# Second attention's sums of weights: turned, inverted and spread by VectorE in 32 by 32 blocks in place of a matrix product, a logarithm and an exponential

### What does this kernel compute?

```
def _L2_conv_ref(x, Wq, bq, Wk, bk, Wv, bv, gamma):      # N_HEADS = 8
    xp = jnp.pad(x, ((0, 0), (p, p), (p, p), (0, 0)), mode='reflect')
    q = _to_heads(_conv1x1(x, Wq, bq), N_HEADS)
    k = _to_heads(_conv1x1(xp, Wk, bk), N_HEADS)
    v = _to_heads(_conv1x1(xp, Wv, bv), N_HEADS)
    energy = jnp.einsum('bhdq,bhdk->bhqk', q, k)
    attn = jax.nn.softmax(energy, axis=-1)
    out = jnp.einsum('bhdk,bhqk->bhdq', v, attn)
    return gamma * out + x
...
def _forward(x, ...):                                     # the fourth layer
    x = x + _afno(_ln(x, n1_g, n1_b), afno_w1, afno_b1, afno_w2, afno_b2)
```

### Which lines change?

The sums are no longer spread by a matrix product and no longer inverted through a logarithm and an exponential. VectorE does both, in three steps for two phases at a time (nine groups k = 0 to 8; the last two are single phases): it turns all 32 x 32 blocks of the phases' columns of `r_o` into `r_stk` (`turn_sums`), after which the sums of a block stand in one column; it inverts these columns alone, 16 of them for two phases (`invert_sums`); and it turns them back with each inverse repeated 32 times (the second half of `invert_sums`), after which the inverse stands in all 32 rows of its strip. The first seven groups begin when VectorE has done its last maxima; the turn of group k+1 stands ahead of the inversion of group k.

The product with the inverse is made by GpSimd for groups 0 to 5 (semaphore `og0`) and by VectorE for groups 6, 7 and 8 (`normalised2`, semaphore `og`). TensorE loses the eight products `denominator(4, i)`. ScalarE loses `normalise(4, ...)`. `heads2` waits for four products of GpSimd for the first image, and for all six and VectorE's three for the second. TensorE's order becomes `heads2` 0, 1, 2, `centre` of tile 0, `heads2` 3, and then the remaining centres and variances as before. In `key_affine`, later on, two waits on two semaphores become one wait on one.

```
-            def denominator(layer, i):
-                mm(ps[:, den_bank(layer, i), :], dens, og(i) if layer == 3 else o4(i)).then_inc(sem("den"), 1)
+            def denominator(i):
+                mm(ps[:, den_bank(i), :], dens, og(i)).then_inc(sem("den"), 1)
 
             def heads2(t):
                 img, qh = t // 2, t % 2
-                pe.wait_ge(sem("og"), 4 * img + 4)
+                pe.wait_ge(sem("og0"), 2 * NT + (4 if img == 0 else 6))
+                if img:
+                    pe.wait_ge(sem("og"), 3)
+                if t == 3:
+                    pe.wait_ge(sem("accev2"), PH)
...
-            pe.wait_ge(sem("accev2"), PH)
-
-            for i in range(2 * NT):
-                denominator(4, i)
-            for t in range(NT):
-                heads2(t)
-            norm(1, lambda t: xt[:, tile(t)], "x3_ready")
+            def x3_tile(t):
+                return xt[:, tile(t)]
+
+            pe.wait_ge(sem("exp2"), 2 * PERIODS)
+            heads2(0)
+            heads2(1)
+            heads2(2)
+            centre(1, 0, x3_tile, "x3_ready")
+            heads2(3)
+            for t in range(1, NT):
+                centre(1, t, x3_tile, "x3_ready")
+                variance(1, t - 1)
+            variance(1, NT - 1)
...
-            normalise(4, range(2 * NT))
             norm(1)
...
-            def normalised(layer, items):
-                for i in items:
-                    dve.wait_ge(sem("rec"), 2 * NT * (layer - 3) + i + 1)
-                    v.tensor_tensor(o4(i), o4(i), rec(layer, i), ALU.mult)\
-                        .then_inc(sem("og"), 1)
+            def turn_sums(k, m, n):
+
+                dve.wait_ge(sem("accev2"), m + n)
+                v.transpose(sums_turned(k)[:, 0:256 * n], r_o[:, 256 * m:256 * (m + n)]).then_inc(sem("sums_t"), 1)
+
+            def invert_sums(k, m, n):
+                dve.wait_ge(sem("sums_t"), k + 1)
+                v.reciprocal(inverse_sums(m, n), sums_turned(k)[:, 0:256 * n].rearrange("p (j c) -> p j c", c=32)[:, :, HD]).then_inc(sem("sums_i"), 1)
+                dve.wait_ge(sem("sums_i"), k + 1)
+                v.transpose(spread_sums(m, n).rearrange("p (j c) -> p j c", c=32),
+                            inverse_sums(m, n).unsqueeze(2).to_broadcast([C, 8 * n, 32])).then_inc(sem("rec"), 1)
+
+            def normalised2(k, m, n):
+                dve.wait_ge(sem("rec"), 2 * NT + k + 1)
+                o = r_o[:, 256 * m:256 * (m + n)]
+                v.tensor_tensor(o, o, spread_sums(m, n), ALU.mult).then_inc(sem("og"), 1)
...
-            normalised(4, range(2 * NT))
+            turn_sums(0, 0, 2)
+            for k in range(7):
+                if k < 6:
+                    turn_sums(k + 1, 2 * k + 2, 2)
+                invert_sums(k, 2 * k, 2)
+            turn_sums(7, 14, 1)
+            normalised2(6, 12, 2)
+            invert_sums(7, 14, 1)
+            normalised2(7, 14, 1)
+            turn_sums(8, 15, 1)
+            invert_sums(8, 15, 1)
+            normalised2(8, 15, 1)
             for t in range(NT):
                 dve.wait_ge(sem("hb"), NT + t + 1)
...
             g.tensor_scalar(lkbn, vv("lkbc"), float(TOK), None, ALU.mult).then_inc(sem("kpre"), 1)
+            for k in range(6):
+                pool.wait_ge(sem("rec"), 2 * NT + k + 1)
+                g.tensor_tensor(o4(k), o4(k), spread_sums(2 * k, 2), ALU.mult).then_inc(sem("og0"), 1)
+            pool.wait_ge(sem("og0"), 2 * NT + 6)
             pool.wait_ge(sem("kpre"), 5)
             pool.wait_ge(sem("in_w3"), 16)
             g.tensor_tensor(kg1, mlg, ww(r_tab, W3A, "lkg"), ALU.mult).then_inc(sem("kpre"), 1)
```

More of the change, by code:

```diff
@@ L339, in piece, with rec @@
             return region[:, column:column + TILE]
-        def rec(layer, i):
-            return piece(r_stk, 8192 + TILE * (i % 4) if i < 4 or layer == 3 else 4096 + TILE * (i - 4))
+        def rec(i):
+            return piece(r_stk, 8192 + TILE * (i % 4))
         def og(i):
@@ L391, in out_bank, with den_bank, sums_turned, inverse_sums @@
             return 1 + 2 * img
-        def den_bank(layer, i):
-            return 7 if layer == 3 and i < 4 else i
+        def den_bank(i):
+            return 7 if i < 4 else i
+        def sums_turned(i):
+            return piece(r_stk, TILE * (i % 2))
+        def inverse_sums(m, n):
+            return r_stk[:, 1024 + 8 * m:1024 + 8 * (m + n)]
+        def spread_sums(m, n):
+            return r_stk[:, 4096 + 256 * m:4096 + 256 * (m + n)]
         x3n = r_o[:, 0:2048]
@@ L675, in l0_job @@
                         pe.wait_ge(sem("yg"), 1)
-                    denominator(3, i)
+                    denominator(i)
                 elif s in BC:
@@ L741, in _ @@
             pe.wait_ge(sem("acc0"), acn[-1])
-            denominator(3, 4)
-            denominator(3, 5)
+            denominator(4)
+            denominator(5)
             pe.wait_ge(sem("kd"), len(PE_TAPS))
@@ L755, in _ @@
                 last.then_inc(sem("conv"), 1)
-            denominator(3, 6)
+            denominator(6)
             pe.wait_ge(sem("sig"), NT)
-            denominator(3, 7)
+            denominator(7)
             pe.wait_ge(sem("in_w2"), 16)
@@ L1117, in _ @@
         def _(act):
[L1118 to L1126, removed]
             def square(k, t):
@@ L1205, in job0 @@
                     act.wait_ge(sem("den"), i + 1)
-                    nc.scalar.activation(rec(3, i), ps[:, 7, :], ACT.Ln).then_inc(sem("lnd"), 1)
+                    nc.scalar.activation(rec(i), ps[:, 7, :], ACT.Ln).then_inc(sem("lnd"), 1)
                 elif j in BC:
@@ L1228, in rest0 @@
                     act.wait_ge(sem("lnd"), i + 1)
-                    nc.scalar.activation(rec(3, i), rec(3, i), ACT.Exp, scale=-1.0).then_inc(sem("rec"), 1)
+                    nc.scalar.activation(rec(i), rec(i), ACT.Exp, scale=-1.0).then_inc(sem("rec"), 1)
             act.wait_ge(sem("zeros"), 2)
@@ L1279, in _ @@
                 act.wait_ge(sem("den"), i + 1)
-                nc.scalar.activation(rec(3, i), ps[:, i, :], ACT.Ln).then_inc(sem("lnd"), 1)
+                nc.scalar.activation(rec(i), ps[:, i, :], ACT.Ln).then_inc(sem("lnd"), 1)
                 act.wait_ge(sem("lnd"), i + 1)
-                nc.scalar.activation(rec(3, i), rec(3, i), ACT.Exp, scale=-1.0).then_inc(sem("rec"), 1)
+                nc.scalar.activation(rec(i), rec(i), ACT.Exp, scale=-1.0).then_inc(sem("rec"), 1)
             for t in range(2):
@@ L1680, in key_affine @@
                 dve.wait_ge(sem("kv"), img + 1)
[L1681 to L1684, removed]
+                v.tensor_copy(sums[:, img:img + 1], ps[:, sum_bank(img), C:C + 1]).then_inc(sem("kvs"), 1)
+                v.tensor_tensor(kvx[:, img, :], ps[:, sum_bank(img), 0:C], kg1, ALU.mult).then_inc(sem("kvs"), 1)
+                dve.wait_ge(sem("kvs"), 2 * img + 2)
                 v.scalar_tensor_tensor(kvt[:, img, :], kg2, sums[:, img:img + 1], kvx[:, img, :], ALU.mult, ALU.add).then_inc(sem("kvt"), 1)
@@ L1790, in normalised0 @@
                 pool.wait_ge(sem("rec"), i + 1)
-                g.tensor_tensor(og(i), og(i), rec(3, i), ALU.mult).then_inc(sem("og0"), 1)
+                g.tensor_tensor(og(i), og(i), rec(i), ALU.mult).then_inc(sem("og0"), 1)
             def residual0(t):
```

### Where does the old version spend its time?

The page is one execution under the profiler, slowest core; times in us unless marked ns, Lnnn a source line. Parts: engine busy times, 40 slices in busy tenths (PEclk is TensorE's granted clock), DMA queues, the critical chain, the costliest instruction groups (busy, mean ns, idle before and its releaser), DMA issues.

```text
span 528.1 us, 10669 instructions
## 1 busy us (share of the span) xinstructions
PE 497.2 (94%) x4158; PEld 276.1 (52%) x4158; DVE 375.3 (71%) x717; ACT 357.0 (68%) x687; POOL 128.3 (24%) x104
## 2 busy tenths in 40 slices
PE   5899999999999999899899999999999989788997
PEld 2576676665343433343333433334584466655785
DVE  1566765567768999688799999933546655948996
ACT  2788888988434888576688877898465626437442
POOL 4010000121643899991215000000072000000000
PEclk9999999999999999999999999999999999989999
DMA  8900000000004300005350000005000000000011
GB/s 273 410 10 2 1 3 1 2 2 2 0 0 69 53 1 2 1 2 85 62 95 2 1 2 2 1 1 210 0 2 1 2 1 2 0 0 1 0 42 40
DMA packets 5522, 18.31 MB, mean 35 GB/s; under 512 B 1632, under 2 KB 1760, under 8 KB 5088
## 3 DMA queue, kind: packets, MB, share of 16 engines
q1 hardware_dynamic: 5472, 17.63, 11.8%
HBM read 11.86 MB, written 1.05 MB: 24 GB/s over the span
## 4 chain that ended last, share of the span: by engine, by line
PE 70%; POOL 12%; ACT 6%; DVE 5%; SPq 3%; issue 2%; DMA 1%; POOLq 0%; ACTq 0%; DVEq 0%
PE ps L459 61%; PE ps L615 7%; POOL r_tab L1860 4%; POOL x L1862 4%; SPq L515 3%; POOL stkr L1811 1%; POOL stk3r L1811 1%; PE ps L805 1%; ACT r_p L1135 1%; ACT r_p L1137 1%; DVE r_p L1666 1%; DVE hidlo L1750 1%; ACT r_p L1321 1%; DMA xt<-in_xT 1%; DVE r_prt L1670 1%
## 5 line engine op out<-in xcount | busy, mean ns | idle before, releaser
L1477 DVE TENSOR_REDUCE mx<-ps 128x2 f32<-128x1024 f32 x128 | 154.9, 1222 | 18.9 <-PE ps L459 17.7
L1321 ACT ACTIVATE r_p<-ps 128x512 f32<-128x512 f32 x256 | 140.4, 598 | 41.1 <-PE ps L459 36.9
L459 PE MATMUL ps<-r_p,r_v 128*32 128x256 f32 (+3 forms) x1344 | 93.7, 364 | 0.7 <-ACT r_o L1325 0.5
L459 PE MATMUL ps<-stkr 48*128 48x512 f32 (+1 forms) x384 | 85.6, 452 | 4.2 <-DMA stkr<-nhi 1.8
L1547 DVE CUSTOM_DVE_ANT_0 r_p<-ps,r_tab 128x209 f32<-128x209 f32 (+1 forms) x128 | 45.0, 401 | 31.6 <-PE ps L459 31.6
L459 PEld LDWEIGHTS ps<-stkr 48*128 48x128 f32 (+1 forms) x384 | 35.4, 184 | 53.2 <-ACT r_p L1321 23.8
L1163 ACT ACTIVATE r_p<-r_p,mx 128x209 f32<-128x209 f32 (+1 forms) x128 | 57.4, 486 | 7.0 <-DVE mx L1547 6.6
L459 PEld LDWEIGHTS ps<-r_p,r_v 128*32 128x32 f32 (+3 forms) x1344 | 28.1, 108 | 49.3 <-ACT r_p L1321 23.1
L615 PE MATMUL ps<-cst,r_p 128*95 128x128 f32 (+2 forms) x320 | 43.8, 276 | 1.5 <-ACT r_p L1171 1.0
L615 PEld LDWEIGHTS ps<-cst,r_p 128*95 128x95 f32 (+2 forms) x320 | 35.9, 148 | 17.7 <-issue 8.5
L1171 ACT ACTIVATE r_p<-ps 95x512 f32<-95x512 f32 (+2 forms) x48 | 28.2, 588 | 9.0 <-PE ps L615 8.8
(11 more groups left out here) (209 smaller groups left out, 795.8 us busy)
## 6 DMA issues: line engine op xcount, KB each, us to landing
r_tab<-in_tab SPq DMA_DIRECT2D x4, 836.0 KB, 13.3
r_tab<-in_w SPq DMA_DIRECT2D x1, 2688.0 KB, 9.9
stkr<-nhi SPq DMA_DIRECT2D x32, 64.0 KB, 2.4
cst<-in_cst SPq DMA_DIRECT2D x1, 1252.5 KB, 18.1
r_tab<-in_tab SPq DMA_DIRECT2D x2, 532.0 KB, 6.4
r_tab<-in_tab SPq DMA_DIRECT2D x1, 1064.0 KB, 9.9
xt<-in_xT SPq DMA_DIRECT2D x4, 256.0 KB, 6.5
stkr<-nlo SPq DMA_DIRECT2D x16, 64.0 KB, 2.3
```

The lines of the kernel that those rows point to most:

```text
L459: return nc.tensor.matmul(out, lhsT, rhs, start=start, stop=stop, **kw)
L1321: nc.scalar.activation(pa2[:, u % 12, :], ps[:, l2_bank(u), :], ACT.Exp).then_inc(sem("exp2"), 1)
L1477: v.tensor_reduce(mx[:, o:o + 2], ps[:, bank:bank + 2, :], AXIS.X, ALU.max).then_inc(sem("p1" if i % 8 < 7 else "p8"), 1)
```

### How long did it take before?

| | us |
|---|---|
| device time, median of 3 runs | 530.53 |
| lowest and highest run | 529.90, 534.08 |
| span of the profiled execution, first to last instruction | 528.1 |
| TensorE busy | 497.2 |
| VectorE busy | 375.3 |
| ScalarE busy | 357.0 |
| GpSimd busy | 128.3 |

### What was predicted before the run?

The path from 360.25 to 385.57 us, TensorE's products then the layer norm, was taken to count in full; ending it at 378.1 gains 7.5 us, so 530.53 - 7.5 = 523.0 us, range 521.2 to 527.0.

### Did it help?

The kernel now needs 1.0% less time.

The changed kernel's median is 526.79 us over 11 runs (524.43 to 535.9), beside 533.3 us over 11 runs of the kernel before (529.01 to 542.07). These medians take in disturbed runs; the ratio leaves them out: 0.990, 95% interval 0.9873 to 0.9926. So the change saves 1.0% or 5.3 us (3.9 to 6.7) of 530.53 us. The profiled execution of the changed kernel took 527.81 us, its span 526.0 against 528.1 before: 2.1 us less, where 7.5 were forecast.

A forecast was written before the change was run, and what follows sets the result against it.

The forecast's parts named there:

- The local sum: End of second attention to layer norm's last offset: ends at 378.1 instead of 385.57, gain 7.5 us.
- The wait in front of tile 2: TensorE, `heads2` tile 2: starts 0.8 us after TensorE is free, because VectorE's new work ends at 364.37.
- TensorE's steps behind tile 2: `heads2` at 1.7 us and `centre` at 0.86 us each, bringing the layer norm's logarithms at 370.67.
- Reciprocal dear: Rival: VectorE's reciprocals of 16 numbers take 0.292 us, about 1.0 us less gain, 524.0 us; chance 0.22.
- The turn at half rate: Rival: VectorE's turns take 1.285 us, tile 2 starts 9.5 us later, kernel slower at 532.5 us; chance 0.09.
- the threshold: VectorE's turns: the gain is gone at 1.16 us per turn.
- GpSimd and VectorE in each other's way: Rival: GpSimd's products hold up VectorE; in full 530.6 us, small 524.0; chance 0.12 for full or half, 0.1 small.
- What follows is shifted as a whole: Everything after the layer norm's last offset, Fourier part onward, just moves earlier, so the span goes from 528.1 to 520.6 us.
- lost further on: Rival: the time won returns as a later wait, for instance at GpSimd's splitting of weights; about 530 us, chance 0.03.

The follow-up runs named there:

- r6: Changed kernel with GpSimd's six products moved to VectorE, which then makes all nine; 532.48 us, before 530.87 us.
- r7: Changed kernel with each of VectorE's 18 turns made twice, the first into a place nobody reads; 538.82 us, before 530.87 us.
- r4: Changed kernel with eight unread products of 32 columns added at the front of TensorE's program; ratio to before 0.9868.
- r8: Changed kernel with eight unread products by the matrix dens put back on TensorE ahead of heads2; 531.55 us, before 530.87 us.
- r9: Changed kernel with four small unread products added at the front of TensorE's program; 530.71 us.
- r10: Changed kernel with 64 small unread products added at the front of TensorE's program; 528.62 us beside 533.24 us before.
- r1: Changed kernel run and profiled once more without an edit; ratio to before 0.9891.
- r5: Changed kernel with eight small products at TensorE's front and unread products filling its key-stage waits; 523.05 us beside 530.87 us before, ratio 0.9848.

### Why was the prediction right in place and wrong in size?

**The local sum held, in part by luck.** Forecast 7.5 us, measured 7.66. Turns were put at 0.69 and took 0.67 to 0.71; for 256 columns 0.42 forecast, 0.40 to 0.45 measured; the reciprocal of 16 numbers 0.18 against 0.21. Each bound had been drawn from the earlier trace rows, and each value lay next to the row that was chosen. The first logarithm came at 371.00 and the last offset ended at 378.42, where 370.7 and 378.1 had been given from a last maximum that now began 0.51 us later.

**The wait in front of tile 2 didn't come.** 0.8 us had been forecast. VectorE ended at 363.46, not 364.37, although it began 0.51 later. A cycle of turn, reciprocal and turn back took 1.475 us (350.63 to 352.11 in the rows), not 1.65. I had put a gap of 0.03 us between any two operations. Only the turn back, which needs the reciprocal ahead of it, stands behind such a gap (350.63 + 0.21, then 350.88); an operation that doesn't need the one ahead starts 0.07 to 0.09 us before its recorded end (349.41 against 348.80 + 0.69, 352.11 against 351.51 + 0.67). TensorE came to tile 2 at 363.93, so the wait became a slack of 0.5 us; r6 and r7 used it up and show that there is no more than that to spare.

**TensorE's steps behind tile 2 were put too short.** Without the wait the prediction's own sum gives 8.3 us, and 7.66 came. From tile 2 to the first logarithm it had 6.30 us (364.37 to 370.67); measured were 7.07 (363.93 to 371.00). Tile 2 took 2.06 us (to 365.99) where 1.7 had been put, the first `centre` 1.06 (to 367.05) where 0.86 had been put. So the missing wait and the longer steps, 0.8 us each, cancel, and the sum agrees to 0.2 us because of it.

**The rivals.** *Reciprocal dear* didn't occur: 0.21 us for 16 numbers and 0.19 to 0.20 for 8, not 0.29. The Trainium skill, "VectorE: DVE Perf Modes", section "Walkthrough: the 8-slice pipeline in each mode", gives the reciprocal a repeat count of 8. An eightfold cost isn't to be seen in these lengths. *The turn at half rate* didn't occur; r7 shows that it would have made the way longer than before, as the threshold said: 9.6 us more on VectorE, where the forecast for this rival had 9.5. *GpSimd and VectorE in each other's way* didn't occur for turns and reciprocals: GpSimd's six products took 1.27 to 1.29 us (1.275 in the earlier trace rows). This agrees with the Trainium skill, "SBUF — State Buffer", section "Who interferes with whom", on instructions with one SBUF input; the one VectorE product of two inputs that met a GpSimd product (360.09 us) took 0.78 us, while such products took 0.65 to 0.69 in r6 and r7 where none stood beside them.

**The step that failed is "What follows is shifted as a whole".** In the Fourier part TensorE's program was no longer the same 16 records further back, and the same 256 records of small products met a second interruption: 1.66 us of the 7.66, shown by r4, r8, r9 and r10, which alter nothing there but the count. What is left, 6.0 us or 1.1%, is what r1 shows against the profile of before at the same clock, and lies inside the intervals of both ratios (0.990, that is 5.3 us, and 0.9891). The rival "lost further on" was in the text with 0.03 and with a wrong place, GpSimd's splitting of weights. The kernel before already had one such interruption of 1.28 us with the releaser "issue", in a stretch that I took for unchanged and didn't look at.

The measured ratio puts the changed kernel at 525.2 us beside the 530.53, inside the range of 521.2 to 527.0. That is luck too: the upper part of the range was drawn for a dear reciprocal and for contention, and neither came. The 2.4 us that the section on time and profile before lays around the first and the last instruction set a median against the span of another execution; in each of the later runs it is 1.8 (527.81 beside 526.0). The forecast gain doesn't hang on it.

The remaining 3.39 us between the two profiles I put down to the clock of one execution, since r1 doesn't have them; that the change has no part in the length of the fall is likely by the counts above and not shown. What decides in which execution the clock falls, and for how long, stays open; so does whether the later start of the last maximum (348.80 against 348.29) means anything, since it lay between 347.39 and 349.41 in all kernels but r5, r9 and r10.

### What carries over to other kernels?

A forecast of "the rest only shifts" needs a look at the waits for nothing ("issue") in the rest: where hundreds of small products run, removing instructions far ahead can move or add an interruption, and a few idle products in the front can take it away again. Compare two profiles by stretches between fixed marks, not by their spans, and take a second profile of the same kernel before giving a lost microsecond a cause. When a sum agrees with the measurement, compare its terms too: here two errors of 0.8 us cancelled. A chain of small operations on one engine can replace matrix products at no cost as long as its end is earlier than the moment at which its last result is asked for; here 0.5 us was left, less than one more product of 0.69 us on that engine.

### What did the runs show that was not expected?

- In a stretch of small products (2.10 us for 128 records) TensorE stopped for 0.84 to 1.86 us, at places that lie 128 of its records apart and move with the number of instructions ahead of them; one packet of some 16 KB of the instruction queue moved in each such piece.
- In one stage with waits on ScalarE and VectorE (1.21 us the longest at its beginning) TensorE fell to 1.2 GHz for 13.6 us in one execution and for 3.4 in another of the same kernel; with the waits filled by unread products it stayed at 2.4 GHz in the three kernels that had them, and the rest of the span was 129.49 to 129.53 us in all three.
- A reciprocal of 128 x 16 numbers costs VectorE 0.21 us and a 32 by 32 turn of 128 x 512 numbers 0.67 to 0.71 us, about the price of a copy of that size (0.692 in the earlier trace rows).
- Two neighbours on VectorE overlap by 0.07 to 0.09 us in the profile where the second doesn't need the first, and stand 0.03 us apart where it does.
